# Cross attention in head pairs: score matmuls of two heads alternate on the two halves of the contraction rows, and one reduction finds both heads' maxima

**Trace summary.** How to read it: one execution, slowest core, us unless ns; L and a number is a source line. 1 busy time by engine, 2 the same in 40 slices (tenths; PEclk the granted TensorE clock), 3 DMA queues, 4 the chain that set the end, 5 groups by cost and what they waited for, 6 DMA issues and landing times. The chain is left out here.

```text
span 2028.8 us, 33905 instructions
## 1 busy us (share of the span) xinstructions
PE 1749.2 (86%) x11205; PEld 1600.4 (79%) x11206; DVE 1050.9 (52%) x2294; ACT 878.5 (43%) x2315; POOL 678.9 (33%) x809
## 2 busy tenths in 40 slices
PE   4289999999999999999999999879608899999980
PEld 3189899899899899999999999857507788888770
DVE  2556766766766766766766767565511122111114
ACT  2246656656656656656656656532301122121110
POOL 1123223223223223223223323212166665336506
PEclk9589999999999999999999999989759999999995
DMA  6561001001001001001001000077245332233119
GB/s 195 164 234 40 8 7 40 8 9 38 9 10 39 6 13 36 6 13 36 6 17 32 6 8 8 8 231 216 64 150 204 138 134 80 91 130 134 37 42 290
DMA packets 79927, 149.06 MB, mean 73 GB/s; under 512 B 8368, under 2 KB 45888, under 8 KB 79728
## 3 DMA queue, kind: packets, MB, share of 16 engines
q1 hardware_dynamic: 67168, 103.44, 15.6%
q0 software_dynamic: 10688, 43.00, 6.1%
q10 hardware_dynamic: 1904, 0.56, 0.1%
HBM read 97.17 MB, written 46.14 MB: 71 GB/s over the span
## 5 line engine op out<-in xcount | busy, mean ns | idle before, releaser
L575 ACT ACTIVATE prob<-ps_s,nmax 112x746 f32<-112x746 f32 (+1 forms) x512 | 291.7, 581 | 228.4 <-DVE nmax L657 228.4
L767 PE MATMUL ps_s<-K,Q 128*112 128x376 f32 x1536 | 300.4, 344 | 16.6 <-DVE Q L647 15.9
L515 POOL TENSOR_TENSOR prob<-prob,rsum 112x4 f32<-112x4 f32 x256 | 51.7, 202 | 746.4 <-DVE rsum L662 746.4
L1563 PE MATMUL ps_h<-w,x_slotsT 128*128 128x512 f32 x1152 | 274.8, 397 | 12.4 <-POOL w L1464 10.5
L675 DVE TENSOR_TENSOR pT_l<-ps_t,pT_h 125x448 fp32r<-125x448 f32 x384 | 239.7, 624 | 80.1 <-ACT pT_h L586 69.3
L767 PEld LDWEIGHTS ps_s<-K,Q 128*112 128x112 f32 x1536 | 258.2, 178 | 27.2 <-issue 23.8
L657 DVE TENSOR_REDUCE nmax<-ps_s 112x1 f32<-112x746 f32 (+1 forms) x512 | 251.9, 541 | 26.0 <-PE ps_s L767 24.6
L1563 PEld LDWEIGHTS ps_h<-w,x_slotsT 128*128 128x128 f32 x1152 | 217.5, 191 | 58.0 <-issue 11.2
L780 PE MATMUL ps_t<-ident,prob 112*125 112x112 f32 x1536 | 232.5, 274 | 28.5 <-DVE pT_l L675 16.6
L780 PEld LDWEIGHTS ps_t<-ident,prob 112*125 112x125 f32 x1536 | 210.3, 190 | 38.4 <-DVE pT_l L675 21.8
L516 POOL TENSOR_SCALAR prob<-prob,rsum 112x746 f32<-112x746 f32 x256 | 230.3, 900 | 0.0
(11 more groups left out here) (202 smaller groups left out, 3219.5 us busy)
## 6 DMA issues: line engine op xcount, KB each, us to landing
stage<-in_L_ffn_c_fc POOLq DMA_DIRECT2D x6, 3072.0 KB, 11.4
slots_scratch<-zero SPq DMA_DIRECT2D x1, 15104.0 KB, 48.4
stage<-in_L_ffn_c_proj POOLq DMA_DIRECT2D x6, 1536.0 KB, 7.4
x_slots<-slots_scratch SPq DMA_DIRECT2D x34, 256.0 KB, 2.7
slots_scratch<-y SPq DMA_DIRECT2D x32, 256.0 KB, 2.1
oT_scratch<-oT SPq DMA_DIRECT2D x64, 112.0 KB, 1.7
o_raw<-oT_scratch SPq DMA_DIRECT2D x8, 896.0 KB, 8.7
stage<-in_L_ffn_c_fc SPq DMA_DIRECT2D x2, 3072.0 KB, 11.9
```

The source lines that it names most:

```text
L575: last = nc.scalar.activation(prob[:, k % 2, q, :, a:e], ps_s[:, q, :, a:e], ACT.Exp, bias=nmax[:, k % 2, q, i:i + 1], accum_out=sums[:, k ...
L767: mm = nc.tensor.matmul(ps_s[:, q, h, 0:KHP], Q[:, s % 2, a, k % 2, q * TQ:(q + 1) * TQ], K[:, s % 2, m, h, :], start=(i == 0), stop=(i == 2))
L1563: mm = nc.tensor.matmul(ps_h[:, j], xT[:, a, c], W1[buf][:, m, c, j * 512:(j + 1) * 512], start=(n == 0), stop=(n == 3 * XC - 1))
```

**Starting point.**

- median of 3 runs: 2031.05 us (2029.64 to 2036.3)
- profiled execution, span: 2028.8 us
- PE busy: 1749.2 us (86%)
- PEld busy: 1600.4 us (79%)
- DVE busy: 1050.9 us (52%)
- ACT busy: 878.5 us (43%)
- POOL busy: 678.9 us (33%)
- DMA: 149.06 MB, mean 73 GB/s

**Reference program.**

```python
# x (8, 224, 512), context (8, 750, 384), 16 heads of 64
q_in = x @ Wq + _lora(x, q_down, q_up, q_alpha)
org_ctx, ipa_ctx = context[:, :746, :], context[:, 746:, :]
k_in = org_ctx @ Wk + _lora(org_ctx, k_down, k_up, k_alpha)
v_in = org_ctx @ Wv + _lora(org_ctx, v_down, v_up, v_alpha)
out = _attention(q_in, k_in, v_in)          # softmax(q k^T / 8) v per head
out = out + _attention(q_in, ipa_ctx @ Wk_ipa, ipa_ctx @ Wv_ipa)
x = x + (out @ Wo + bo + _lora(out, o_down, o_up, o_alpha))
x = x + ffn(_layernorm(x))                  # 8 experts, top 2
```

**Change tried.** The unit of the softmax pipeline was one head with both query tiles; it becomes one query tile (112 rows) of a pair of heads, so there are again 16 units per batch. The score matmuls contract over the 64 partitions of their head only, head 0 on partitions 0 to 63 and head 1 on 64 to 127, alternating, each head into PSUM banks of its own; the zero padding of the query buffer is gone, and its split is one instruction of ScalarE and one of VectorE. One VectorE reduction gives the maxima of both heads over the 746 ordinary columns. The 4 image columns get one maximum, one shift, one exponential and one sum for both heads. All four score banks now belong to one unit, and the next unit's scores wait for both exponentials of this one. The transposed probabilities are single-buffered, values are multiplied for a pair at once every second unit, and the projections are dealt out anew. On every engine the softmax work of the next unit stands ahead of this unit's transposes.

```diff
+    ctx = [("ctx", c) for c in range(KCN)]
+    xs = [("x", q) for q in range(QT)]
+    keys = lambda s: [("k", s, 0), ("k", s, 1)]
+    query = lambda s: [("q", s)]
     values = lambda g: [("v", g, c) for c in range(KCN)]
-    own = prep + pair(0) + values(0) + pair(1)[:1]
-    prologue = list(enumerate(own))
-    rest = pair(1)[1:]
-    for s in range(2, PAIRS):
-        rest += values(s // 2)[(s % 2) * 3:(s % 2) * 3 + 3] + pair(s)
-    rest = list(enumerate(rest, len(own)))
-    assert len(own) + len(rest) == GROUPS
-    per_head = [rest[3 * k:3 * k + 3] for k in range(HEADS)]
-    after = {13: prologue[:8], 14: prologue[8:13], 15: prologue[13:]}
-    return prologue, per_head, after
+    v0 = values(0)
+    own = ctx + v0[:1] + keys(0) + xs + query(0) + v0[1:] + keys(1)
+    order = []
+    def take(items):
+        order.extend(items)
+        return [(len(order) - len(items) + i, what) for i, what in enumerate(items)]
+    prologue = take(own)
+    slots = []
+    for s in range(PAIRS - 2):
+        v = values(s // 2 + 1)[s % 2 * 3:s % 2 * 3 + 3]
+        slots.append([[], take(query(s + 1)), take(v[:1]), []])
+        slots.append([take(v[1:]), take(keys(s + 2)[:1]), take(keys(s + 2)[1:]), []])
+    last_query = take(query(PAIRS - 1))
+    assert len(order) == GROUPS
+    p = prologue
+    ahead = [[[], p[0:2], p[2:4], []],
+             [p[4:6], p[6:7], p[7:8], p[8:9]],
+             [[], p[9:11], p[11:12], p[12:14]],
+             [p[14:16], p[16:17], p[17:18], p[18:19]]]
+    slots += [[[], last_query, [], []], [[], [], [], []], [[], [], [], []], [[], [], [], []]]
+    ahead = [[[], [], [], []]] * (UNITS - 4) + ahead
+    return prologue, slots, ahead, {what: n for n, what in enumerate(order)}
...
-        Q = sb("Q", [P, 2, 2, 2, N], F32R)
+        Q = sb("Q", [P, 2, 2, N], F32R)
         V = sb("V", [KC, 2, KCN, VH, 2 * DH], F32R)
         vipa = sb("vipa_rows", [2, 2, VH * 2 * DH])
-        prob = sb("prob", [TQ, 2, QT, 2, KHP])
-        pT = [sb(f"pT_{p}", [KC, 2, KCN, N], F32R) for p in "hl"]
-        nmax = sb("nmax", [TQ, 2, QT, 2])
-        sums = sb("sums", [TQ, 2, QT, 2])
-        rsum = sb("rsum", [TQ, 2, QT, 2])
+        prob = sb("prob", [TQ, 2, 2, 2, KHP])
+        pT = [sb(f"pT_{p}", [KC, 2 * KCN, N], F32R) for p in "hl"]
+        nmax = sb("nmax", [TQ, 2, 2, 2])
+        ishift = sb("ipa_shifted", [TQ, 2, 2, 2, 2])
+        iexp = sb("ipa_exp", [TQ, 2, 2, 2, 2])
+        sums = sb("sums", [TQ, 2, 2, 2])
+        rsum = sb("rsum", [TQ, 2, 2, 2])
         one = sb("one", [2, 1])
         zero = sb("zero", [P, D // 2])
         low_o = sb("low_o", [DH, 2, N])
-        oT = sb("oT", [P, 2, N])
-        ps_s = psum("ps_s", [TQ, QT, 2, 512])
+        oT = sb("oT", [DH, 2, 2, N])
...
-            def normalise(b, k, q):
-                pool.wait_ge(rsum_ready, scores_unit(b, k, q) + 1)
-                p = prob[:, k % 2, q]
-                nc.gpsimd.tensor_tensor(p[:, :, 0:2], p[:, :, 0:2], rsum[:, k % 2, q, 1:2].rearrange("p (o u) -> p o u", o=1).to_broadcast((TQ, 2, 2)), ALU.mult)
-                nc.gpsimd.tensor_scalar(p[:, :, 2:KH], p[:, :, 2:KH], rsum[:, k % 2, q, 0:1], 1.0, ALU.mult, ALU.mult).then_inc(prob_ready, 1)
-            def keys(b, todo, ahead):
-                for n, what in todo:
+            def normalise(b, u):
+                i = u % 2
+                pool.wait_ge(rsum_ready, unit_no(b, u) + 1)
+                nc.gpsimd.tensor_tensor(prob[:, i, :, :, 0:2], iexp[:, i],
+                                        rsum[:, i, 1].rearrange("p (a o u) -> p a o u", o=1, u=1).to_broadcast((TQ, 2, 2, 2)), ALU.mult)
+                for a in range(2):
+                    p = prob[:, i, a, :, 2:KH]
+                    last = nc.gpsimd.tensor_scalar(p, p, rsum[:, i, 0, a:a + 1], 1.0, ALU.mult, ALU.mult)
+                last.then_inc(prob_ready, 1)
...
-                        nc.scalar.copy(Q[0:DH, s % 2, 0, 0, :], ps_g[0:DH, 0:N])
-                        last = nc.scalar.copy(Q[DH:P, s % 2, 0, 1, :], ps_g[DH:P, 0:N])
+                        last = nc.scalar.copy(Q[:, s % 2, 0, :], ps_g[:, 0:N])
...
-            def exponentials(b, k, q):
-                act.wait_ge(max_ready, scores_unit(b, k, q) + 1)
-                for i, (a, e) in enumerate(((2, KH), (0, 2))):
-                    last = nc.scalar.activation(prob[:, k % 2, q, :, a:e], ps_s[:, q, :, a:e], ACT.Exp,
-                                                bias=nmax[:, k % 2, q, i:i + 1], accum_out=sums[:, k % 2, q, i:i + 1])
-                last.then_inc(exp_done, 1)
...
+            def ipa_exponentials(b, u):
+                act.wait_ge(ishift_ready, unit_no(b, u) + 1)
+                nc.scalar.activation(iexp[:, u % 2], ishift[:, u % 2], ACT.Exp).then_inc(iexp_done, 1)
+            def exponentials(b, u, a):
+                act.wait_ge(max_ready, 2 * unit_no(b, u) + (a + 1))
+                nc.scalar.activation(prob[:, u % 2, a, :, 2:KH], ps_s[:, a, :, 2:KH], ACT.Exp,
+                                     bias=nmax[:, u % 2, 0, a:a + 1], accum_out=sums[:, u % 2, 0, a:a + 1]).then_inc(exp_done, 1)
...
+                for u in range(UNITS):
+                    at, more, nxt = slot(b, u, last)
                     if more:
+                        ipa_exponentials(*nxt)
+                    if u % 2:
+                        high(b, at[0][:1])
                     if more:
+                        for a in range(2):
+                            exponentials(*nxt, a)
+                    high(b, at[0][1:] if u % 2 else at[0])
+                    turned_part(b, u, 0)
+                    high(b, at[1])
+                    turned_part(b, u, 1)
+                    if u % 2 and u > 2:
+                        out_part(b, u // 2 - 1)
+                    high(b, at[2])
+                    turned_part(b, u, 2)
+                    high(b, at[3])
+                out_part(b, PAIRS - 1)
...
-            def maxima(b, k, q):
-                dve.wait_ge(scores_ready, scores_unit(b, k, q) + 1)
-                for i, (a, e) in enumerate(((2, KH), (0, 2))):
-                    last = nc.vector.tensor_reduce(nmax[:, k % 2, q, i:i + 1], ps_s[:, q, :, a:e], AX.XY, ALU.max, negate=True)
-                last.then_inc(max_ready, 1)
...
+            def maxima(b, u):
+                dve.wait_ge(scores_ready, unit_no(b, u) + 1)
+                i = u % 2
+                nc.vector.tensor_reduce(nmax[:, i, 1], ps_s[:, :, :, 0:2], AX.XY, ALU.max, negate=True).then_inc(imax_ready, 1)
+                dve.wait_ge(imax_ready, unit_no(b, u) + 1)
+                nc.vector.tensor_tensor(ishift[:, i], ps_s[:, :, :, 0:2],
+                                        nmax[:, i, 1].rearrange("p (a o u) -> p a o u", o=1, u=1).to_broadcast((TQ, 2, 2, 2)), ALU.add).then_inc(ishift_ready, 1)
+                nc.vector.tensor_reduce(nmax[:, i, 0], ps_s[:, :, :, 2:KH], AX.XY, ALU.max, negate=True).then_inc(max_ready, 2)
+                dve.wait_ge(iexp_done, unit_no(b, u) + 1)
+                nc.vector.tensor_reduce(sums[:, i, 1], iexp[:, i], AX.XY, ALU.add).then_inc(isum_ready, 1)
+            def reciprocals(b, u):
+                dve.wait_ge(isum_ready, unit_no(b, u) + 1)
+                dve.wait_ge(exp_done, 2 * unit_no(b, u) + 2)
+                nc.vector.reciprocal(rsum[:, u % 2], sums[:, u % 2]).then_inc(rsum_ready, 1)
...
+                        maxima(*nxt)
+                    low(b, at[0])
+                    if more and u % 2:
+                        reciprocals(*nxt)
+                    turned_part(b, u, 0)
+                    if more and not u % 2:
+                        reciprocals(*nxt)
+                    low(b, at[1])
+                    turned_part(b, u, 1)
+                    if u % 2 and u > 2:
+                        out_part(b, u // 2 - 1)
+                    low(b, at[2])
+                    turned_part(b, u, 2)
+                    low(b, at[3])
+                    if u == 11 and not last:
...
-            def score(b, k, q, first=False):
-                s = k // 2
-                if k % 2 == 0 and q == 0:
-                    n = 11 if s == 0 else next(n for n, w in per_head[2 * s - 2] if w[0] == "q") + 1
-                    pe.wait_ge(group_done, group_no(b, n, 0))
+            def score(b, u, first=False):
+                s, q = u // 2, u % 2
+                if q == 0:
+                    pe.wait_ge(group_done, group_no(b, number["q", s] + 1, 0))
                     pe.wait_ge(kipa_ready, b * PAIRS + (s + 1))
                 if not first:
-                    pe.wait_ge(exp_done, scores_unit(b, k, q) - 1)
+                    pe.wait_ge(exp_done, 2 * unit_no(b, u))
                 for h in range(2):
-                    for i, (a, m) in enumerate(passes):
-                        mm = nc.tensor.matmul(ps_s[:, q, h, 0:KHP], Q[:, s % 2, a, k % 2, q * TQ:(q + 1) * TQ], K[:, s % 2, m, h, :],
-                                              start=(i == 0), stop=(i == 2))
```

(228 more changed lines are left out.)

27 lines of the change are left out of this document (3 added, 24 removed).

**Forecast.** TensorE was taken to bound attention before, and a chain of about 9.0 us a unit after; against 9.35 us, 0.35 to 0.4 us less times 128 gave 48 us less: 1983 us, range 1930 to 2030.

**Outcome.** Change in run time: +4.3%.

| kernel | median of four runs, us | span of the profiled execution |
|---|---|---|
| before | 2031.01 | 2028.8 |
| changed | 2119.93 (2116.03 to 2121.64) | 2114.3 |

The changed kernel is slower: ratio 1.0431, 95% interval 1.041 to 1.0453.

A forecast was written before the change was run, and what follows sets the result against it.

The forecast's parts named there:

- TensorE sets the pace before: Attention: TensorE busy 142.76 of 150 us at clock 0.99, with VectorE at 100 and ScalarE at 89.
- Score matmuls on different halves of the rows run side by side: Score burst on TensorE: two matmuls using different row halves overlap, so 2.29 us becomes about 1.15.
- A chain, not TensorE's work, sets the unit after the change: Attention unit: scores' end to next scores takes 8.5 us, about 9.0 mean with handovers; TensorE's own work would allow 8.2.
- The comparison of the chain with the time of a unit before: Attention: about 9.0 us a unit against 9.35 before, 0.35 to 0.4 us less, times 128, 48 us less.
- The turn was given the same gain: Attention: 0.35 to 0.4 us less applied to all 128 units, with no separate term for the batch turn.
- Nothing after attention changes: The part of the kernel behind attention: no change in time expected.
- The way to end slower that the forecast named: Attention scores: halves do not overlap, burst stays 2.29 us, chain 10.1 us, kernel about 2110 us; slower overall given 0.14.

**Why the prediction was wrong: the forecast chain was compared with an average that was not its like.**

**The main cause of the measured outcome.** The changed kernel (2119.93 us against 2031.01, ratio 1.0431) places the next unit's maxima and exponentials ahead of the cast of this unit's first transposes. The transposes have one bank of PSUM (the memory into which TensorE writes), so the second transposes, the third and the next scores stand behind that cast. TensorE's wait for the low part of the transposed probabilities, whose subtraction frees the bank, rose from 9.9 to 92.9 us in 1000. Three runs of the changed kernel with small edits show it. With the cast alone moved between the two exponentials the kernel took 2038.18 us; with the two heads' maxima found by two reductions instead of one it took 2049.52; with both it took 2001.85, 1.4% under the kernel before. The same order given to the kernel before, without pairing, took 2659.89 us, though there a gap without projections and a lower clock add to the loss. The 70 to 118 us that the edits of this chain give back compare with the 89 us that were lost.

**TensorE sets the pace before: right.** It is busy 956.66 us of the 1000 from 300 to 1300 us, inside attention; after the change only 872.02.

**Score matmuls on different halves of the rows run side by side: right.** The burst of 12 score matmuls of a unit went from 2.29 to 1.28 us (1.15 forecast). The Trainium skill, "TensorE: Matmul & The Clock Gate", section "Part 3: Packing small matmuls — row/col tiling", says that matmuls with few contraction rows, placed on different row groups, run concurrently; the trace agrees, as the matmuls of the two heads start in pairs, 2 to 7 ns apart. With all matmuls of one head ahead of the other's the burst took 1.72 us, as the halves then overlap in part, and the kernel 2175.13 us, 55 us more.

**A chain, not TensorE's work, sets the unit after the change: right, and in the mean also in size.** The chain was forecast as maxima, two exponentials, cast and subtraction of the first transposes, second and third transposes, next scores: 8.5 us, and 9.3 in every second unit, 9.0 in the mean with handovers. Measured were 8.9 and 9.2 in turns, 9.09 in the mean, for the 11 steady units of a batch, those away from the turn to the next batch. The 8.9 are only in small part the chain's: these units hold the value products, and with both edits they still took 8.75, while the others fell from 9.20 to 7.99.

**The comparison of the chain with the time of a unit before: here it failed.** The forecast set its 9.0 us against 9.35 and took 0.35 to 0.4 us off each of 128 units, 48 us in all, to 1983 us. 9.35 us was 1000 us divided by 107 heads, and that mean mixes two kinds of unit: 11 steady ones of 8.75 us and five of the batch turn with 10.9 each (54.5 us together), in which the next batch's context and query rows are prepared. The 9.0 was worked out for a steady unit. Its like before was 8.75, so that the same chain forecast meant a loss: measured +0.34 us, about 30 us over the 88 steady units of 8 batches. The clock in these units was 0.99 to 1.00, so this loss is nearly all the chain's.

**The turn was given the same gain: wrong.** The forecast names no turn, and counts its 0.35 to 0.4 us for all units. The turn went from 54.5 to 60.5 us, about 41 us over seven turns. The chain has a part in it: with the cast between the exponentials and two reductions the turn took 53.5 us, with the projections dealt as in the change. But the clock has one too. It was at the lower of its two levels (1.2 GHz instead of 2.4) for 60 us of the seven turns, and for 7 before. An estimate from this: 53 us more at half the clock cost at most 26 of the 41 us, if TensorE had work throughout. With the two edits it was 22 us, so the time at the lower level shrank with the chain; what each took was not separated. With 3.3 us at the start and 8.5 us behind the start of the last score burst, 30 + 41 gives 83 of the 85.5 us between the spans.

**Nothing after attention changes: right.** Behind the last value matmul both kernels take 708.8 us. The 8.5 us lie in front of it, in the last units of attention.

**The way to end slower that the forecast named gave about 2110 us, near the measured time, by a mechanism that did not happen.** It had the halves not overlapping and the burst staying at 2.29 us; they did overlap. Its sum was off as well: a chain of 10.1 us against 9.35, times 128, is 96 us more, about 2127 and not 2110. The near hit is luck and no evidence for it.

**One instruction for both maxima.** The single reduction of VectorE over 1492 columns takes 1.70 us; the two over 746 take 1.76 to 1.77 together, so the merger saves VectorE 0.07 us a unit. In exchange the first exponential waits for both heads: from the start of the reduction it begins after 1.74 us, and after 0.95 with two. On an engine that is idle 42% of the stretch that is a bad trade: with two reductions the changed kernel took 70 us less.

**What stays open.** The granted clock in 300 to 1300 us fell from 1.00 to 0.97 with the idler TensorE, and between the start of the last score burst and the last value matmul from 0.80 (16.7 us) to 0.63 (25.3 us). That part of the loss was not separated from the chain. That the clock fell because the chain made TensorE idle is likely, but no run here holds one of them fixed.

**What to carry to other kernels.**

When a chain is weighed against "the time per unit now", take the distance of two like units from the timeline, not a stage's time divided by its count: a periodic expensive unit hides in that mean. With one buffer between TensorE and the engine that empties it, no long operation of the next unit should stand ahead of the emptying on that engine; lay it between or behind, or give TensorE enough other work there. Merging two operations saved only 0.07 us here, and it costs the whole time of the second wherever something waits for the first.

**What the runs showed of the hardware.**

- Score matmuls of 64 rows, 112 weight columns and 376 moving columns, alternating between the halves of the array, start in pairs, a pair every 0.17 us: 12 in 1.28 us, where 12 of 128 rows took 2.29.
- Ordered so that all but one pair of neighbours use the same half, 12 still took only 1.72 us, where about 2.1 was expected. Their starts form two rows, 0.44 us apart, so the second half's first matmul started ahead of the first half's fourth. Which start belongs to which half is read from the spacing; the trace does not name it.
- The granted clock was lower where TensorE idled more: 1.00 with TensorE busy 956.66 us of 1000, 0.97 with 872.02, 0.87 with 741.72. It did not follow the busy time alone: with two reductions it was 0.98 at 912.62 us, and with the cast moved 0.97 at 923.62. In the slowest kernel matmuls of one projection start about 0.22 us apart at 715 us, and 0.12 apart at 707 us, so stretches run at the lower of the two levels, 1.2 GHz instead of 2.4.
